# Cross-attention kernel: the second x behind the maxima of a pair, the third x's statistics later, one query projection ahead of the second value block, and a fourth pair scored in quarters

## The chip, the cores and the metric

One core of one Trainium2 chip. The metric is the device time of one execution in microseconds (us), median of three runs. Engines: PE is TensorE (matmuls), DVE is VectorE, ACT is ScalarE, POOL is GpSimd, SP is SyncE, which here only issues DMAs. Each engine works through its own instructions in order; between engines there are semaphores only.

## The reference, cut to what matters

x has 32 batch entries of 512 tokens by 512 features, the context 32 entries of 77 keys by 512. All is float32.

```python
xs = layernorm(x);  xc = layernorm(context)          # gamma, beta
q = xs @ Wq + bq;   k = xc @ Wk + bk;   v = xc @ Wv + bv   # 16 heads of 64
scores = einsum('bhqd,bhkd->bhqk', q, k) / 8
o = einsum('bhqk,bhkd->bhqd', softmax(scores), v)
out = o @ Wo + bo + x
```

## The kernel before, in words

**Two parts.** `project_context` (the first 240 us) splits the weights into a rounded part and a rest, computes keys and values of all 32 contexts and puts them in DRAM. `attend` then runs over the 32 batch entries. Every projection is three passes (`three_passes`, L38 to L40): high by high, high by low, low by high, each a matmul of 128 by 128 by 512; one projection of a 128-column block over the four feature chunks is 12 of them.

**A batch entry** is worked in eight pairs of heads, p = 0 to 7. For each pair PE projects the queries (`project_queries`), ACT adds the bias (`query`), PE computes scores, DVE takes the maxima over the keys (`maxima`, L892), ACT takes the exponentials and their sums (`exponentials`, L1015, eight of 128 by 77), DVE inverts the sums (`reciprocals`, L909), POOL multiplies (`divide`, L812) and DVE turns the block over (`transpose_probs`, L902). In step p PE does the projection of pair p and then the scores of pair p - 1; DVE does maxima and reciprocals of pair p - 1 and the transposition of pair p - 2. The values are weighed one batch entry later: `weigh_values` (L1115, 192 small matmuls) for pairs 0 to 3 in step 1 and for pairs 4 to 7 in step 2. ACT and DVE take each result out of PSUM as a high part (`output_high`, L1025) and a low part (`output_low`, L916, semaphore `o_lo`). The output projection follows in portions (`OUT_UNITS`) from step 3 on, into the banks from which the low parts were read.

**Two ways of scoring a pair.** `scores` (L1102) is four matmuls of 128 by 128 by 154, two token tiles to a bank; it waits for the exponentials of the pair before half by half (`exp_ready`). `scores_by_head` (L1085) is sixteen matmuls of 64 by 64 by 77, in the four quarters of the array, with one head to a bank; ahead of it `scores_may_begin` waits for both halves of the exponentials of the pair before, and that wait stands inside the query projection, ahead of its last chunk (three of 12 matmuls). `SPLIT_PAIRS = [0, 4, 3]` says how many pairs are scored by head: none in batch 0, four in batch 1, three in batches 2 to 31. A float32 matmul is two instructions in the trace, so that a pair has 8 or 32 of them.

**The next x** goes through DVE in small parts between the maxima: statistics (`x_statistics`, L136, and `x_aggregate`, L145), the inverse deviation on POOL (`x_inverse_deviation`, L152 and L154), `normalise_x` (L844), a block transposition (`turn_x`, L851), 16 DMAs that rearrange it (`shuffle_x` on SP), gamma and beta (`shift_x`, L857), rounding (`x_round`, L173), and the rest (`x_low`, L181, partly on POOL). The first query projection of the next batch entry waits for these parts chunk by chunk.

**The first two batch entries are written out apart from the loop** (`past` is 0 and 1; the loop over batches 2 to 30 has `past` 2). Batch 0 prepares the second x (x of batch 1), in `second_x(p)`: statistics in step 0, `x_normalise` in step 1, four PE transposes a chunk (`transpose_second_x`, L1157) in step 2, `shift_second_x` (L863) in steps 2 and 3, rounding in step 4, the low parts in steps 5 and 6. `second_x(p)` stands at the end of a step on DVE, behind the reciprocals. When the last low part is done SP loads the third x (x of batch 2) into the same buffer. Its statistics are taken in step 0 of batch 1, behind the reciprocals of pair 7 and ahead of the maxima of pair 0.

Of the kernel before, what the change touches and what calls it, by code (L numbers as in the profile page):

```python
# [640 lines left out]
def attend(nc, sem, sb, banks, g):  # L641
# [21 lines left out]
    with ExitStack() as st:  # L663
# [43 lines left out]
        x_blocks = x_n[:, :, :].rearrange("p t d -> p (t d)").rearrange("p (j t k) -> p t j k", t=QT, k=SQ)  # L707
        x_turned = x_in[:, :, :].rearrange("p t d -> p (t d)").rearrange("p (c r e) -> p c r e", c=DC, r=QUADS)

        SPLIT_PAIRS = [0, 4, 3]  # L710

        def by_head(past, p):

# [82 lines left out]
        def _(pool):  # L796
# [5 lines left out]
            def divide(b, p, heads):  # L802

                for h in range(2):
                    if heads:
                        pr = prob[:, p % 2, :, h, 0:KEYS]
                        rc = recip[:, p % 2, :, h]
                    else:
                        pr = prob[:, p % 2, 2 * h:2 * h + 2].rearrange("p t a k -> p (t a) k")[:, :, 0:KEYS]
                        rc = recip[:, p % 2, 2 * h:2 * h + 2].rearrange("p t a -> p (t a)")  # L810
                    pool.wait_ge(recip_ready, 2 * (PAIRS * b + p) + h + 1)
                    pool.tensor_tensor(pr, pr, rc[:, :, None].to_broadcast([P, 4, KEYS]), ALU.mult).then_inc(probs_ready, 1)  # L812
# [6 lines left out]
            def batch(b, past, last):  # L819
                if past >= 1:  # L820
                    divide(b - 1, 7, False)
                for p in range(1, PAIRS):
                    if p == 7 and past and not last:
                        x_low(pool, g, b + 1, range(DC // 2), x_split_g)
                    if p == 1 and not last:
                        x_inverse_deviation(pool, g, b + 1)
                    divide(b, p - 1, by_head(past, p - 1))
                    if p in (2, 3) and past >= 1:
                        residual(b - 1, [2 * p - 4, 2 * p - 3])

# [9 lines left out]
        def _(dve):  # L840
# [24 lines left out]

            def second_x(p):

                if p == 0:
                    x_statistics(nc, dve, g, 1, range(QT))
                    x_aggregate(nc, dve, g, 1)  # L870
                if p in (2, 3):
                    shift_second_x(2 * p - 4)
                    shift_second_x(2 * p - 3)
                if p == 4:
                    x_round(nc, dve, g, 1, range(DC))
                if p in (5, 6):
                    x_low(dve, g, 1, [2 * p - 10, 2 * p - 9], x_split_g if p == 5 else x_split_v)

            def copy_keys(b, part, used):

# [50 lines left out]
            def batch(b, past, last):  # L931
                for p in range(PAIRS):
# [8 lines left out]
                        x_low(dve, g, b + 1, [3], x_split_v)  # L941
                    if one:
                        maxima(*one, by_head(past, one[1]))
                    if two:
                        transpose_probs(*two, past == 0 or (past == 1 and p < 2))
                    if p == 1:
# [6 lines left out]
                    if p == 6 and past and not last:  # L953
                        dve.wait_ge(q_projected, PAIRS * (b + 1))
                        x_round(nc, dve, g, b + 1, range(DC))
                    if p == 1 and past == 0:
                        x_normalise(nc, dve, g, 1, range(QT))
                    if one:
                        reciprocals(*one, by_head(past, one[1]))
                    if p == 0 and past and not last:  # L960
                        x_statistics(nc, dve, g, b + 1, range(QT))
                    if p == 0 and past and not last:
                        x_aggregate(nc, dve, g, b + 1)
                    if p == 0 and past >= 2:
                        add_residual(b - 2, 3, False)
                    if p == 0 and past and not last:
                        normalise_x(b + 1, range(0, 2))
                    if p in (1, 2) and past >= 1:
                        output_low(b - 1, p - 1)
                    if p == 2 and past and not last:  # L970
                        normalise_x(b + 1, range(2, QT))
                    if p == 3 and past and not last:
                        turn_x(b + 1)
                    if past == 0:
                        second_x(p)
                    if p == 6 and past and not last:
                        x_low(dve, g, b + 1, [2], x_split_v)

# [72 lines left out]
        def _(pe):  # L1051
# [109 lines left out]
            def batch(b, past):  # L1161
                for p in range(PAIRS):
                    one = None if past == 0 and p < 1 else (b - (p < 1), (p - 1) % PAIRS)
                    if p < 7 and not (past == 0 and p == 0):
                        project_queries(b, p, past == 0, one if one and by_head(past, one[1]) else None)
                    if one and by_head(past, one[1]):
                        scores_by_head(one[1])
                    elif one:
                        scores(*one, past == 0)
                    if p == 2 and past == 0:  # L1170
                        for c in range(DC):
                            transpose_second_x(c)
                    if p in (1, 2) and past >= 1:
                        weigh_values(b - 1, p - 1, past == 1)
                    if p == 0 and past >= 2:
                        output(b - 2, OUT_UNITS[0])
                    if p >= 3 and past >= 1:
                        output(b - 1, OUT_UNITS[p])
                    if p == 6:
                        project_queries(b, 7, past == 0)  # L1180
# [46 lines left out]
```

## Time and profile before

| what | value |
|---|---|
| median of three runs | 2106.62 us (2105.91 to 2108.54) |
| the profiled execution, its own time | 2108.45 us |
| its span in the trace | 2106.1 us |
| granted TensorE clock, mean of the span | 0.998 |
| PE busy | 2083.1 us, 99% |
| DVE / ACT / POOL busy | 1281.8 / 1021.2 / 677.0 us |

Outside the span lie 2.35 us of the profiled execution. A row of the timeline gives the start in us from the span's start, the duration, the engine, the line, what is written and read, the number of instructions, and in brackets the idle time of the engine ahead of it with what ended it. Matmuls overlap: their pace is the distance of their starts, not their duration. Batch 0 of `attend` begins at some 240 us, batch 1 at some 276 us, batch 2 at some 338 us.

### The profile page before, as it was taken

The page shows a single profiled execution, that of the slowest core. Times are in us where ns is not written, and L with a number is a line of the kernel's source. Part 1 is how long each engine was busy: PE and PEld are TensorE (multiplying, and loading weights), DVE is VectorE, ACT ScalarE, POOL GpSimd, SP SyncE. Part 2 cuts the span into 40 slices and gives each one's busy share as a digit, 9 for nine tenths or more (in the row PEclk, how much of TensorE's full clock was granted, in tenths as well). Part 3 has the DMA queues.
Part 4 walks back from the last instruction along what each step waited for, and adds up shares of the span by engine and source line. Part 5 has one row for each costly group of instructions (what it writes and reads, how often), then busy time and mean ns, then how long its engine had stood idle before and what let it go on. Part 6 is the DMA issues. An engine that isn't in the chain of part 4 may idle for free.

```text
span 2106.1 us, 63218 instructions
## 1 busy us (share of the span) xinstructions
PE 2083.1 (99%) x23822; PEld 1747.2 (83%) x23822; DVE 1281.8 (61%) x2730; ACT 1021.2 (48%) x4737; POOL 677.0 (32%) x793
## 2 busy tenths in 40 slices
PE   8999989999999999999999999999999999999999
PEld 7888868888888888888888888888888888888887
DVE  7333566666666666666666666666666666666643
ACT  3322255544555555555544555555555554555552
POOL 2000233333333333333333333333333333333331
PEclk9999999999999999999999999999999999999999
DMA  7342334343343444444343433443343343434421
GB/s 265 130 140 99 99 78 105 93 104 92 97 101 93 105 110 103 100 101 104 91 110 85 103 95 99 105 110 101 100 103 98 97 105 85 108 88 101 110 64 56
DMA packets 184723, 217.54 MB, mean 103 GB/s; under 512 B 51376, under 2 KB 113840, under 8 KB 184688
## 3 DMA queue, kind: packets, MB, share of 16 engines
q1 hardware_dynamic: 176144, 196.89, 36.6%
q10 hardware_dynamic: 8544, 20.19, 2.5%
q8 instruction: 22, 0.36, 0.1%
q14 instruction: 13, 0.11, 0.0%
HBM read 131.81 MB, written 53.74 MB: 88 GB/s over the span
## 4 chain that ended last, share of the span: by engine, by line
PE 97%; DVE 1%; ACT 1%; DMA 1%; issue 0%; SPq 0%; POOL 0%; ACTq 0%; DVEq 0%
PE bank L38 26%; PE bank L40 25%; PE bank L39 25%; PE bank L1115 9%; PE bank L1102 8%; PE bank L1085 3%; ACT prob L1015 1%; DMA x_in<-in_x 1%; PE bank L550 0%; DVE x_stats L136 0%; DVE o_s L173 0%; DVE x_s L181 0%; PE bank L1157 0%; PE bank L610 0%; DMA spare<-in_ctx 0%
## 5 line engine op out<-in xcount | busy, mean ns | idle before, releaser
L812 POOL TENSOR_TENSOR prob<-prob,recip 128x308 f32<-128x308 f32 x512 | 384.8, 762 | 1103.9 <-DVE recip L909 1103.9
L1015 ACT ACTIVATE prob<-bank,neg_max 128x77 f32<-128x77 f32 x2048 | 632.2, 335 | 209.1 <-DVE neg_max L892 209.0
L1002 ACT ACTIVATE q_s<-bank,bq_c 128x512 f32<-128x512 f32 x256 | 176.2, 688 | 686.0 <-PE bank L40 665.4
L1015 ACT ACTIVATION_READ_ACCUMULATOR prob<-bank,neg_max 128x1 f32 x2048 | 439.9, 215 | 0.0
L38 PE MATMUL bank<-wo_s,o_s 128*128 128x512 f32 x1024 | 421.5, 412 | 0.0
L892 DVE TENSOR_REDUCE neg_max<-bank 128x4 f32<-128x308 f32 x512 | 232.6, 475 | 288.3 <-PE bank L1102 258.9
L40 PE MATMUL bank<-wo_s,o_s 128*128 128x512 f32 x1024 | 400.2, 391 | 0.0
L39 PE MATMUL bank<-wo_s,o_s 128*128 128x512 f32 x1024 | 399.8, 390 | 0.0
L38 PE MATMUL bank<-x_s,wq_s 128*128 128x512 f32 x992 | 394.0, 397 | 3.8 <-ACT prob L1015 3.8
L40 PE MATMUL bank<-x_s,wq_s 128*128 128x512 f32 x992 | 386.4, 390 | 0.0
L39 PE MATMUL bank<-x_s,wq_s 128*128 128x512 f32 x992 | 386.3, 389 | 0.0
L902 DVE STREAM_TRANSPOSE pT_s<-prob 128x768 f32<-128x768 f32 x256 | 247.9, 968 | 0.6 <-POOL prob L812 0.6
L38 PEld LDWEIGHTS bank<-x_s,wq_s 128*128 128x128 f32 x992 | 186.1, 188 | 52.0 <-issue 15.3
L40 PEld LDWEIGHTS bank<-wo_s,o_s 128*128 128x128 f32 x1024 | 192.2, 188 | 43.7
L38 PEld LDWEIGHTS bank<-wo_s,o_s 128*128 128x128 f32 x1024 | 192.4, 188 | 37.4 <-issue 0.3
L39 PEld LDWEIGHTS bank<-wo_s,o_s 128*128 128x128 f32 x1024 | 192.7, 188 | 34.3
L40 PEld LDWEIGHTS bank<-x_s,wq_s 128*128 128x128 f32 x992 | 186.2, 188 | 39.9
L39 PEld LDWEIGHTS bank<-x_s,wq_s 128*128 128x128 f32 x992 | 186.3, 188 | 36.9
L909 DVE RECIPROCAL recip<-sums 128x4 f32<-128x4 f32 x512 | 84.0, 174 | 199.6 <-ACT prob L1015 186.0
L1102 PEld LDWEIGHTS bank<-k_s,q_s 128*128 128x128 f32 x1296 | 187.8, 189 | 19.4 <-issue 4.2
L1102 PE MATMUL bank<-k_s,q_s 128*128 128x154 f32 x1296 | 197.3, 294 | 4.4 <-ACT prob L1015 4.4
L1115 PE MATMUL bank<-pT_s,v_r 32*64 32x128 f32 x12288 | 193.8, 274 | 3.7 <-issue 2.8
(93 smaller groups left out, 2234.1 us busy)
## 6 DMA issues: line engine op xcount, KB each, us to landing
v_r<-v_scratch SPq DMA_DIRECT2D x128, 256.0 KB
x_bo<-in_x SPq DMA_DIRECT2D x32, 1024.0 KB, 5.8
out<-o_out SPq DMA_DIRECT2D x128, 256.0 KB, 2.1
x_in<-in_x SPq DMA_DIRECT2D x124, 256.0 KB, 4.1
x_n<-x_in SPq DMA_DIRECT2D x480, 64.0 KB, 2.0
k_in<-k_scratch SPq DMA_DIRECT2D x32, 308.0 KB, 3.2
v_scratch<-spare ACTq DMA_DIRECT2D x19, 512.0 KB, 3.1
k_scratch<-spare ACTq DMA_DIRECT2D x32, 256.0 KB, 2.0
```

The costliest lines, as they stand in the source:

```text
L38: nc.tensor.matmul(out, s_hi, m_hi, start=first, stop=False)
L39: nc.tensor.matmul(out, s_hi, m_lo, start=False, stop=False)
L40: return nc.tensor.matmul(out, s_lo, m_hi, start=False, stop=last)
L812: pool.tensor_tensor(pr, pr, rc[:, :, None].to_broadcast([P, 4, KEYS]), ALU.mult).then_inc(probs_ready, 1)
L892: nc.vector.tensor_reduce(neg_max[:, p % 2, :, h] if heads else neg_max[:, p % 2, 2 * h:2 * h + 2, :].rearrange("p t a -> p (t a)"), ps_s[ ...
L902: nc.vector.transpose(pT_s[:, p].rearrange("p t a k -> p (t a k)"), prob[:, p % 2].rearrange("p t a k -> p (t a k)")).then_inc(probs_trans ...
L909: nc.vector.reciprocal(recip[:, *part], sums[:, *part]).then_inc(recip_ready, 1)
L1002: nc.scalar.activation(q_s[:, p % 2, :].rearrange("d (t q i) -> d q t i", t=QT, q=QUADS), ps_proj[p % 2][:, :].rearrange("d (q t i) -> d q ...
L1015: last = nc.scalar.activation(prob[:, p % 2, t, a, 0:KEYS], ps_s[h][:, n * KEYS:(n + 1) * KEYS], ACT.Exp, bias=neg_max[:, p % 2, t, a:a + ...
L1085: mm = nc.tensor.matmul(ps_s[a][toks, t * KEYS:(t + 1) * KEYS], query_tile(p, t)[head, toks], k_s[head, p, cols], start=True, stop=True)
L1102: mm = nc.tensor.matmul(ps_s[h][:, (t % 2) * W2:(t % 2 + 1) * W2], query_tile(p, t), k_s[:, p, :], start=True, stop=True)
L1115: mm = nc.tensor.matmul(banks[q][a * DH:(a + 1) * DH, s * P:(s + 1) * P].rearrange("d (t i) -> d t i", t=QT), v_r[rows, j, p, a, :], pT_s[ ...
```

## The change

Five things. (1) The third entry of `SPLIT_PAIRS` goes from 3 to 4: pair 3 is scored by head in batches 2 to 31. (2) In batch 0 the steps of `second_x` go one step later and stand directly behind the maxima instead of behind the reciprocals: statistics in step 1, normalising in step 2, PE's transposes in step 3, all four shifts in step 4, rounding in step 5, low parts in steps 6 and 7. (3) In batch 1 the statistics of the third x go from step 0 to step 1, behind `output_low`, and all of `normalise_x` to step 2; POOL takes the inverse deviation behind the division of pair 0 instead of ahead of it. (4) In batch 1 PE projects the queries of pair 3 in step 2, behind the scores of pair 1 and ahead of the second `weigh_values`, with the waits of `scores_may_begin` for pair 2 ahead of its last chunk. (5) The loop keeps its order; only its conditions are rewritten.

```diff
-        SPLIT_PAIRS = [0, 4, 3]
+        SPLIT_PAIRS = [0, 4, 4]
@@ gpsimd, batch
-                    if p == 1 and not last:
+                    if p == 1 and past != 1 and not last:
                         x_inverse_deviation(pool, g, b + 1)
                     divide(b, p - 1, by_head(past, p - 1))
+                    if p == 1 and past == 1:
+                        x_inverse_deviation(pool, g, b + 1)
@@ vector, second_x
-                if p == 0:
+                if p == 1:
                     x_statistics(nc, dve, g, 1, range(QT))
                     x_aggregate(nc, dve, g, 1)
-                if p in (2, 3):
-                    shift_second_x(2 * p - 4)
-                    shift_second_x(2 * p - 3)
+                if p == 2:
+                    x_normalise(nc, dve, g, 1, range(QT))
                 if p == 4:
+                    for c in range(DC):
+                        shift_second_x(c)
+                if p == 5:
                     x_round(nc, dve, g, 1, range(DC))
-                if p in (5, 6):
-                    x_low(dve, g, 1, [2 * p - 10, 2 * p - 9], x_split_g if p == 5 else x_split_v)
+                if p in (6, 7):
+                    x_low(dve, g, 1, [2 * p - 12, 2 * p - 11], x_split_g if p == 6 else x_split_v)
@@ vector, batch
                         maxima(*one, by_head(past, one[1]))
+                    if past == 0:
+                        second_x(p)
                     if two:
                         transpose_probs(*two, past == 0 or (past == 1 and p < 2))
...
-                    if p == 1 and past == 0:
-                        x_normalise(nc, dve, g, 1, range(QT))
                     if one:
                         reciprocals(*one, by_head(past, one[1]))
-                    if p == 0 and past and not last:
+                    if p == 0 and past >= 2 and not last:
                         x_statistics(nc, dve, g, b + 1, range(QT))
-                    if p == 0 and past and not last:
                         x_aggregate(nc, dve, g, b + 1)
                     if p == 0 and past >= 2:
                         add_residual(b - 2, 3, False)
-                    if p == 0 and past and not last:
+                    if p == 0 and past >= 2 and not last:
                         normalise_x(b + 1, range(0, 2))
                     if p in (1, 2) and past >= 1:
                         output_low(b - 1, p - 1)
+                    if p == 1 and past == 1:
+                        x_statistics(nc, dve, g, b + 1, range(QT))
+                        x_aggregate(nc, dve, g, b + 1)
+                    if p == 2 and past == 1:
+                        normalise_x(b + 1, range(0, 2))
                     if p == 2 and past and not last:
                         normalise_x(b + 1, range(2, QT))
                     if p == 3 and past and not last:
                         turn_x(b + 1)
-                    if past == 0:
-                        second_x(p)
@@ tensor, batch
-                    if p < 7 and not (past == 0 and p == 0):
+                    if p < 7 and not (past == 0 and p == 0) and not (past == 1 and p == 3):
                         project_queries(b, p, past == 0, one if one and by_head(past, one[1]) else None)
...
-                    if p == 2 and past == 0:
+                    if p == 3 and past == 0:
                         for c in range(DC):
                             transpose_second_x(c)
+                    if p == 2 and past == 1:
+                        project_queries(b, 3, False, (b, 2) if by_head(past, 2) else None)
                     if p in (1, 2) and past >= 1:
                         weigh_values(b - 1, p - 1, past == 1)
```

## Rows read from the trace of the kernel before

**Rows 1.** The page, busy time, share and instructions of each engine

```profile
PE 2083.1 (99%) x23822; PEld 1747.2 (83%) x23822; DVE 1281.8 (61%) x2730; ACT 1021.2 (48%) x4737; POOL 677.0 (32%) x793
```

**Rows 2.** Windows: length, busy PE, PEld, DVE, ACT, POOL, granted clock, DMA

```profile
245.00:255.00 10.00, 7.94 (x38) 6.84 (x37) 8.69 (x25) 5.70 (x33) 4.05 (x6) 0.83 0.77 126
...
295.00:305.00 10.00, 9.07 (x237) 7.85 (x234) 5.91 (x12) 5.79 (x23) 3.88 (x4) 0.67 0.27 60
```

**Rows 3.** Timeline of PE in batch 0, steps 1 to 3

```profile
243.05 1.21 PE L1102 MATMUL bank<-k_s,q_s 128*128 128x154 f32 x8
243.99 0.50 PE L38 MATMUL bank<-o_s,wq_s 128*128 128x512 f32 x1
...
248.69 0.76 PE L1102 MATMUL bank<-k_s,q_s 128*128 128x154 f32 x4 [1.68 <-ACT prob L1015]
249.82 0.87 PE L1102 MATMUL bank<-k_s,q_s 128*128 128x154 f32 x4 [0.37 <-ACT prob L1015]
250.48 3.54 PE L1157 MATMUL bank<-ident,x_n 128*128 128x128 f32 x16
253.76 0.50 PE L38 MATMUL bank<-o_s,wq_s 128*128 128x512 f32 x1
...
256.63 1.21 PE L1102 MATMUL bank<-k_s,q_s 128*128 128x154 f32 x8
```

**Rows 4.** Timeline of DVE in batch 0

```profile
243.80 2.47 DVE L136 BATCH_NORM_STATS2 x_stats<-x_in 128x6 f32<-128x512 f32 x4 [1.11 <-DMA x_in<-in_x]
...
246.66 0.83 DVE L892 TENSOR_REDUCE neg_max<-bank 128x4 f32<-128x308 f32 x2
...
260.61 1.50 DVE L863 TENSOR_SCALAR x_in<-bank,gam,bet 128x512 f32<-128x512 f32 x2
...
275.30 1.77 DVE L181 TENSOR_TENSOR x_s<-x_in,x_s 128x512 fp32r<-128x512 f32 x2
276.99 0.85 DVE L892 TENSOR_REDUCE neg_max<-bank 128x4 f32<-128x308 f32 x2
277.77 0.96 DVE L902 STREAM_TRANSPOSE pT_s<-prob 128x768 f32<-128x768 f32 x1
```

**Rows 5.** Timeline of DVE in batch 1

```profile
285.12 2.47 DVE L136 BATCH_NORM_STATS2 x_stats<-x_in 128x6 f32<-128x512 f32 x4 [1.57 <-DMA x_in<-in_x]
...
290.39 0.86 DVE L892 TENSOR_REDUCE neg_max<-bank 128x4 f32<-128x308 f32 x2
...
294.04 2.48 DVE L916 TENSOR_TENSOR o_s<-bank,o_s 128x512 fp32r<-128x512 f32 x4 [0.31 <-ACT o_s L1025]
...
305.03 0.99 DVE L844 TENSOR_SCALAR x_n<-x_in,x_mv,x_rstd 128x512 f32<-128x512 f32 x2
...
324.47 1.00 DVE L857 TENSOR_SCALAR x_in<-x_n,gam,bet 128x512 f32<-128x512 f32 x2 [3.02 <-DMA x_n<-x_in]
```

**Rows 6.** Timeline of PE in batch 1, steps 1 to 2

```profile
285.04 2.98 PE L1115 MATMUL bank<-pT_s,v_r 32*64 32x128 f32 x192
...
293.66 0.47 PE L38 MATMUL bank<-x_s,wq_s 128*128 128x512 f32 x1 [3.38 <-ACT prob L1015]
...
296.58 5.29 PE L1115 MATMUL bank<-pT_s,v_r 32*64 32x128 f32 x192 [0.93 <-DVE o_s L916]
```

**Rows 7.** Timeline of PE: scores of pairs 2 and 4, batches 1 and 2

```profile
304.77 0.77 PE L1085 MATMUL bank<-k_s,q_s 64*64 64x77 f32 x32
...
318.84 1.21 PE L1102 MATMUL bank<-k_s,q_s 128*128 128x154 f32 x8
...
364.20 0.76 PE L1085 MATMUL bank<-k_s,q_s 64*64 64x77 f32 x32
...
378.40 0.81 PE L1102 MATMUL bank<-k_s,q_s 128*128 128x154 f32 x5
```

**Rows 8.** Timeline of DVE, batch 14: second reciprocals of pair 2

```profile
1059.49 0.18 DVE L909 RECIPROCAL recip<-sums 128x4 f32<-128x4 f32 x1 [1.05 <-ACT prob L1015]
```

**Rows 9.** Timeline of PE, batch 14: last chunk of pair 4's query projection

```profile
1061.22 0.39 PE L38 MATMUL bank<-x_s,wq_s 128*128 128x512 f32 x1
```

## The prediction

> **What bounds the kernel now.** I read the page's busy shares first: PE is busy 99% of the span, DVE 61% [rows 1]. So time goes only where PE's own work is less or where PE idles. In batches 2 to 31 the timeline of PE repeats itself to 0.1 us with hardly an idle row, so there only PE's instructions count. Then I took the windows and looked for a low clock: it is 0.83 in 245 to 255 us and 0.67 in 295 to 305 us [rows 2], that is, some 3.4 us and 6.6 us at 1.2 GHz instead of 2.4, both in batches 0 and 1. The timeline of PE there shows why time is lost: 1.68 and 0.37 us idle for the exponentials in step 2, and 16 transposes that take 3.28 us to the next start [rows 3]; then 3.38 us idle for the exponentials of batch 1's pair 0, 0.93 us for the low parts, and a value block that takes 5.29 us where its twin took 2.98 [rows 6]. The timeline of DVE shows who was late: in batch 0 the statistics stand ahead of the first maxima, and later a pair of low parts does [rows 4]; in batch 1 the statistics wait for the third x and hold the maxima up to 290.39, though the scores were there at 285.1 [rows 5, 6].
>
> **Prices.** One query projection: 2.87 us (253.76 to 256.63); scores as a whole 0.94 (243.05 to 243.99) [rows 3]. From the start of maxima to PE's restart on the first half of exponentials 2.03 us (246.66 to 248.69), on the second 3.16 (to 249.82), on both by head 3.27 (290.39 to 293.66) [rows 3 to 6]. The maxima can begin 0.7 to 0.8 us behind the start of scores (estimate from the 0.76 that scores by head last [rows 7]). Statistics with the aggregate 2.86 (243.80 to 246.66), maxima 0.85, a shift 0.75, a low part 0.85, a transposition 0.9 to 0.96 [rows 4]; the four low parts of the output 2.48, normalising 0.5 each [rows 5]. The remaining small items of a step on DVE (key copies, reciprocals) I take at 0.2 to 0.8 us.
>
> **Batch 0.** The first maxima start at 243.8 instead of 246.66, and PE goes on with the scores of pair 1 at 243.99 + 2.87 = 246.86, without the idle 1.68. The statistics now run behind these maxima, to 247.6; the maxima of pair 1 start at 248.7 (1.1 late), the second half of its exponentials is there at 251.9, so the scores of pair 2 stall 0.7 us, then the transposes follow (1.64 us, half of 3.28, with the clock up) to 254.2. The two waits for x that used to stand behind the reciprocals now lie under ACT's eight exponentials. DVE's steps are then: step 4 (maxima, four shifts, transposition) 4.9 us, step 5 (rounding and a key copy) 4.2, steps 6 and 7 3.6, against PE's 3.8. The maxima of pairs 4, 5, 6 fall at 262.7, 267.0, 270.6; PE stalls 0.7 and 0.9 us ahead of the second halves of scores 5 and 6, and 0.3 us for the last two low parts. PE's scores of pair 7 begin at 273.95, where they began at 279.0: 5.1 us ahead. The third x is asked for when the last low part is done, at 273.2 instead of 277.1 [rows 4], and by the 8.0 us that this took before (277.1 to 285.12 [rows 4, 5]) is there at 281.2.
>
> **Batch 1.** Exponentials of pair 7: 274.7 + 3.2 = 277.9; PE has been waiting 0.8 us ahead of the last chunk; scores of pair 0 at 278.75, first value block 279.45 to 282.35. The maxima of pair 0 start at 279.55, no longer behind the statistics, so PE's next wait (last chunk of pair 1, at 284.4) is met at 282.8: the idle 3.38 us goes. What is late next: DVE does the low parts from 283.35 to 285.8 and then the statistics to 288.65, and the maxima of pair 1, whose scores are there at 286.1, start only then. Their exponentials end at 291.9. PE runs the moved projection of pair 3 from 286.0 and stands ahead of its last chunk at 288.1, with the value block queued behind that wait: 3.8 us idle (3.3 if I take the short ends of the prices). So the stall is not removed but goes from pair 0 to pair 1, with the second value block behind it. The block ends at 295.6, scores of pair 2 at 296.4; PE waits 0.7 us for the first low part, puts out five units to 300.65; DVE normalises all four tiles (now in one piece, 2.0 us) and starts the maxima at 300.65 too, so the next last chunk waits 1.2 us. Scores of pair 3 start at 304.75, those of pair 4 7.0 us later at 311.75, where they were at 318.84 [rows 7]: 7.1 us ahead; with the short ends of the prices 7.7. I take **7.4**.
>
> Two corrections. Behind the 3.38 us idle before, the clock was low for two stretches and the value block took 2.3 us more [rows 2, 6]. The new stall is as long, but what follows it has one short idle place less (the 0.93), so I count one stretch of 3.4 us at half clock, 1.7 us lost, and since part of it may fall into the idle time, **1.5**. With none it is 0, with two it is 2.4. And the turning of the third x comes 5.3 us earlier (it follows the maxima of pair 2, at 300.65 against 306.0 behind the normalising [rows 5]) against PE's 7.4, and its DMAs already end a wait of 3.02 us on DVE [rows 5]: maxima of pair 5 about 1.3 us late, of which PE feels 0.1 to 0.3, **0.1**. Early part: 7.4 - 1.5 - 0.1 = **5.8 us**.
>
> **The move of projection 3 taken alone.** With the value block first PE would do 2.9 us of work in the stall, and the block's low parts would be done earlier; by the same chain pair 2's scores would start some 3 us sooner. So I count the move as a loss of about 3 us inside the 7.4; its other end is a gain of up to 0.9 us where the low parts come late, as they did at 296.58 [rows 6].
>
> **Quarters for pair 3.** The same work lies between the scores of pair 2 and of pair 4 in batch 1, where pair 3 is already by head, and in batch 2, where it isn't: 318.84 - 304.77 = 14.07 against 378.40 - 364.20 = 14.20 us [rows 7]. So 0.13 us a batch, 30 batches: **3.9 us**. The added wait, for both halves of the exponentials of pair 2 ahead of the last chunk of projection 4, has cover: the second reciprocals of pair 2, which wait for the same exponentials, start at 1059.49, PE reaches that chunk at 1061.22 [rows 8, 9]: 1.7 us. Queued behind it on PE are three matmuls and the scores; nobody else waits. Maxima of pair 3 come at most 0.2 us later, which the 3 us of slack to scores 4 takes.
>
> The page TensorEngine Tiling (Array Packing) of the Trainium skill, section Performance Considerations with the table of theoretical speedup, gives up to twice the rate to operands of 64; by it the 0.94 us of scores would become 0.47, thirty times 0.47 is 14 us, and the kernel would come out near 2087 us. Its Key Properties speak against the change: each change of tiling mode drains the engine. The rows agree with that in sign, as 0.13 us is what is left of the 0.47.
>
> **Sum.** 5.8 + 3.9 = 9.7 us. The profiled execution took 2108.45 us (span 2106.1 and 2.35 around it) and would take 2098.75; it lies 1.8 us over the median, so I set the same 9.7 us against the median: 2106.62 - 9.7 = **2096.9 us**.
>
> **Rivals.**
> (A) The new stall leaves the clock up, or is hidden in part: 7.7 + 3.9 = 11.6, 2095.0 us. For it: idle times of up to 0.9 us in batch 0 left the clock up. Against it: 3.38 us did not [rows 2, 6].
> (B) Two low stretches, as before: 7.4 - 2.4 - 0.1 + 3.9 = 8.8, and if the low parts come late with them another 1 us: 2098.8 us.
> (C) The quarters give nothing in the loop, because a changed phase of DVE's work eats the 0.13: 5.8 only, 2100.8 us. Against it: batch 1's 14.07.
> (D) Batch 1's stalls grow until the early part is worth nothing (the moved projection blocks the value block, which blocks low parts, normalising, turning and the DMAs of x): 3.9 only, 2102.7 us.
> (E) Slower. The wait for pair 2's exponentials inside projection 4, in 30 batches. It decides once those exponentials come over 1.7 us later than now; each us beyond costs 30 us, so 2.2 us late would be -9.7 + 15, 2111.9 us. Against it: nothing that DVE or ACT does in steps 1 to 3 of the loop is changed.
> (F) The full rate of quarters by theory, 2087 us.
>
> **How the numbers follow.** Forecast 0.50, A 0.18, B 0.12, C 0.08, D 0.08, E 0.03, F 0.01. A measurement of this kernel tells 0.2% (4.2 us) from no change. Forecast, A, B, F and most of C are faster by more (5.8 us in C): 0.87. D and the rest are within it: 0.10. E is slower: 0.03. The range takes in forecast, A and B with about a us on either side for my chain of prices and for the median's own spread, and C: 2093.8 to 2100.8 us.
>
> **What would show it.** In the changed trace: no idle row near 248 us on PE; scores of batch 0's pair 7 near 274; statistics of the third x near 286 and the maxima of batch 1's pair 1 directly behind them; a stall of 3 to 4 us on PE ahead of projection 3's last chunk near 288, for exponentials, and a low clock in one stretch behind it; scores of batch 1's pair 4 near 313 (311.75 and the low stretch); 14.07 us from the scores of pair 2 to those of pair 4 in every batch, and 3008 + 30 x 32 = 3968 instructions of scores by head. The forecast is wrong if the statistics end ahead of 287, if PE's stall in batch 1 is under 2 us, or if an idle row for exponentials appears in every batch at projection 4.

## The result and the profile after

| | median of 5 | span of the profiled execution |
|---|---|---|
| before | 2106.04 us (2105.91 to 2108.54) | 2106.1 us |
| after | 2097.32 us (2096.0 to 2099.64) | 2097.8 us |

The ratio is 0.9958, 95% interval 0.9943 to 0.9973. Between the medians that is 8.7 us less, by the interval 5.7 to 12.0 us. Forecast was 2096.9, range 2093.8 to 2100.8. The profiled execution itself took 2099.64 us where 2098.75 was forecast.

The page, busy times and instructions of the changed kernel, answering to [rows 1]:

```profile
PE 2076.7 (99%) x24542; PEld 1730.6 (82%) x24542; DVE 1278.2 (61%) x2730; ACT 1021.8 (49%) x4737; POOL 676.8 (32%) x793
```

PE has 720 matmul instructions more (24 in each of 30 batches) and is busy 6.4 us less.

The timeline of PE of the changed kernel, batch 1 and then scores of pairs 2 and 4 of batch 2 (answering to [rows 6, 7]; L1091 is scoring by head, L1108 scoring as a whole, L1121 the value block):

```profile
284.90 0.76 PE L1091 MATMUL bank<-k_s,q_s 64*64 64x77 f32 x32
...
291.30 0.77 PE L38 MATMUL bank<-x_s,wq_s 128*128 128x512 f32 x1 [3.33 <-ACT prob L1021]
...
292.85 5.09 PE L1121 MATMUL bank<-pT_s,v_r 32*64 32x128 f32 x192
297.87 0.94 PE L1091 MATMUL bank<-k_s,q_s 64*64 64x77 f32 x32
299.44 0.50 PE L38 MATMUL bank<-wo_s,o_s 128*128 128x512 f32 x1 [0.64 <-DVE o_s L920]
...
306.19 0.47 PE L38 MATMUL bank<-x_s,wq_s 128*128 128x512 f32 x1 [1.00 <-ACT prob L1021]
307.05 0.77 PE L1091 MATMUL bank<-k_s,q_s 64*64 64x77 f32 x32
...
314.02 1.21 PE L1108 MATMUL bank<-k_s,q_s 128*128 128x154 f32 x8
...
359.68 0.76 PE L1091 MATMUL bank<-k_s,q_s 64*64 64x77 f32 x32
...
373.75 1.21 PE L1108 MATMUL bank<-k_s,q_s 128*128 128x154 f32 x8
```

Two things are to be seen. In batch 2 the scores of pair 4 begin 373.75 - 359.68 = 14.07 us behind those of pair 2, where it was 14.20 [rows 7]. And in batch 1 the stall of 3.38 us [rows 6] is not gone; it stands, with 3.33 us, ahead of the last chunk of the moved projection 3, and the value block behind it takes 5.09 us, where it took 5.29 [rows 6]. Scores of pair 4 are 318.84 - 314.02 = 4.82 us ahead [rows 7].

The timeline of DVE of the changed kernel (answering to [rows 4, 5]; L896 are the maxima, L136 the statistics, L920 the low parts of the output):

```profile
243.69 1.00 DVE L896 TENSOR_REDUCE neg_max<-bank 128x4 f32<-128x308 f32 x2 [1.08 <-PE bank L1108]
244.72 2.47 DVE L136 BATCH_NORM_STATS2 x_stats<-x_in 128x6 f32<-128x512 f32 x4
...
282.80 2.48 DVE L920 TENSOR_TENSOR o_s<-bank,o_s 128x512 fp32r<-128x512 f32 x4 [0.31 <-ACT o_s L1031]
285.20 2.46 DVE L136 BATCH_NORM_STATS2 x_stats<-x_in 128x6 f32<-128x512 f32 x4
...
288.05 0.83 DVE L896 TENSOR_REDUCE neg_max<-bank 128x4 f32<-128x308 f32 x2
```

The second x's statistics now run behind the first maxima; the third x's run from 285.20, and the maxima of pair 1, whose scores were there at 285.7, start behind them at 288.05.

Windows of the changed kernel (columns as in [rows 2]):

```profile
245.00:255.00 10.00, 9.63 (x58) 8.29 (x57) 9.24 (x25) 7.23 (x41) 4.22 (x6) 1.00 0.84 141
...
285.00:295.00 10.00, 6.67 (x124) 5.11 (x132) 5.09 (x15) 3.25 (x17) 5.07 (x6) 0.78 0.01 2
...
290.00:291.00 1.00, 0.00 (x0) 0.00 (x0) 0.14 (x1) 1.00 (x8) 0.70 (x1) 0.82 0.00 0
...
295.00:305.00 10.00, 9.36 (x184) 7.90 (x168) 6.12 (x12) 4.15 (x16) 0.00 (x0) 0.88 0.61 121
```

The low clock of batch 0 is gone (1.00 where 0.83 stood). That of batch 1 is there: 0.22 and 0.12 of ten us are lost, 3.4 us together, thus 6.8 us at 1.2 GHz. It begins inside the stall, 0.7 us before PE goes on at 291.30 (0.82 in the us from 290), so that part of it costs nothing.

### The profile page after: what moved, and what is told of

The parts are those of the page before. It is cut to its first block, busy times and chain, and to the rows that moved or that the text cites. A ratio compares the mean times of both kernels' runs of the same rounds, so it can differ in the third digit from the quotient of the medians.

```text
span 2097.8 us, 64658 instructions
## 1 busy us (share of the span) xinstructions
PE 2076.7 (99%) x24542; PEld 1730.6 (82%) x24542; DVE 1278.2 (61%) x2730; ACT 1021.8 (49%) x4737; POOL 676.8 (32%) x793
## 4 chain that ended last, share of the span: by engine, by line
PE 86%; DVE 1%; ACT 1%; issue 0%; ACTq 0%; DVEq 0%
PE bank L38 23%; PE bank L39 22%; PE bank L40 22%; PE bank L1121 9%; PE bank L1108 6%; PE bank L1091 4%; ACT prob L1021 1%; DVE o_s L920 0%; DVE x_stats L136 0%; DVE neg_max L896 0%; DVE x_in L865 0%; ACT o_s L1031 0%; DVE x_n L846 0%; DVE pT_s L906 0%; PE bank L1163 0%
## 5 line engine op out<-in xcount | busy, mean ns | idle before, releaser
L896 DVE TENSOR_REDUCE neg_max<-bank 128x4 f32<-128x308 f32 x512 | 229.2, 473 | 279.6 <-PE bank L1108 219.4
L1121 PE MATMUL bank<-pT_s,v_r 32*64 32x128 f32 x12288 | 193.8, 274 | 2.9 <-issue 2.9
L1121 PEld LDWEIGHTS bank<-pT_s,v_r 32*64 32x64 f32 x12288 | 177.9, 131 | 10.0 <-issue 4.7
L920 DVE TENSOR_TENSOR o_s<-bank,o_s 128x512 fp32r<-128x512 f32 x256 | 158.9, 682 | 40.8 <-ACT o_s L1031 40.8
```

Of the source, the lines that this page charges most:

```text
L896: nc.vector.tensor_reduce(neg_max[:, p % 2, :, h] if heads else neg_max[:, p % 2, 2 * h:2 * h + 2, :].rearrange("p t a -> p (t a)"), ps_s[ ...
L920: nc.vector.tensor_tensor(o_s[:, 1, pairs, toks], ps_o[q][:, :].rearrange("d (m s) -> d m s", m=HP), o_s[:, 0, pairs, toks].bitcast(F32), ...
L1121: mm = nc.tensor.matmul(banks[q][a * DH:(a + 1) * DH, s * P:(s + 1) * P].rearrange("d (t i) -> d t i", t=QT), v_r[rows, j, p, a, :], pT_s[ ...
```

## The experiments

Each was timed in turn with the kernel before on its chip; three chips were used, so the ratio to the kernel before is what compares variants of different groups. The short name in front is that of the run.

**1. Quarters alone** (`quarters_only`).

```diff
 (kernel before)
-        SPLIT_PAIRS = [0, 4, 3]
+        SPLIT_PAIRS = [0, 4, 4]
```

> The kernel before with SPLIT_PAIRS = [0, 4, 4] and nothing else. Theory (the quarters are worth 0.13 us a batch, and nothing in the early part depends on them): scores of pair 2 to scores of pair 4 take 14.07 us in every batch instead of 14.20, batches are 57.43 us apart instead of 57.56, and the time falls by 30 x 0.135 = 4.0 us, from 2106.0 to 2102.0. Rival (the quarters pay only together with the new early part, which sets the phase of DVE's work in the loop): no change, 2106.0, with an idle row on PE at projection 4.

Measured: 2104.15 us against 2107.18 before, ratio 0.9984 (0.9975 to 0.9993). From the scores of pair 2 to those of pair 4 it is 14.07 us in every batch of the loop. The scores that open batch 31 begin 1608.8 us behind those of batch 3, which makes 28 batches of 57.46 us, against 57.56 before and 57.43 in the changed kernel. So the 0.13 us of the pair itself is there, and in this execution some 0.03 a batch is given back elsewhere. There is no idle row at projection 4. The theory holds; its size is 3.0 to 4.0 us.

**2. The second x alone** (`second_x_only`). The kernel before with the new `second_x`, called behind the maxima, and PE's transposes in step 3; nothing of the rest.

```diff
 (kernel before)
+                    if past == 0:
+                        second_x(p)
                     if two:
                         transpose_probs(*two, past == 0 or (past == 1 and p < 2))
...
```

> The kernel before with the second x's work alone moved behind the maxima and one step later (batch 0); the third x's statistics stay in step 0 of batch 1, projection 3 stays behind the second value block, three pairs by head in the loop. Theory (batch 0 gives some 5 us, and without the rest of the change batch 1 keeps its old stall for the third x's statistics, which comes earlier as the third x is asked for earlier): scores of pair 7 of batch 0 at 273.5, statistics of the third x at 280.6, maxima of batch 1's pair 0 at 285.8 instead of 290.39, so 4.6 us gained and the same low clock behind the stall: 2101.4. Rival (the later statistics and the moved projection are what brings the early gain): less than 2 us gained, 2104 or more.

Measured: 2103.35 us against 2107.18, ratio 0.9984 (0.9975 to 0.9993), span 2101.5. The timeline of PE of this variant (L1085 by head, L1102 whole, L1115 value block):

```profile
289.02 0.47 PE L38 MATMUL bank<-x_s,wq_s 128*128 128x512 f32 x1 [4.72 <-ACT prob L1015]
290.07 1.31 PE L1085 MATMUL bank<-k_s,q_s 64*64 64x77 f32 x32
291.94 5.08 PE L1115 MATMUL bank<-pT_s,v_r 32*64 32x128 f32 x192 [0.57 <-DVE o_s L918]
...
313.97 1.21 PE L1102 MATMUL bank<-k_s,q_s 128*128 128x154 f32 x8
```

Scores of batch 1's pair 4 begin at 313.97, in the changed kernel at 314.02. So batch 0 brings all of the 4.8 us, and the two changes of batch 1 together bring nothing in these two executions, both of which had a low clock behind the stall. The rival falls. The forecast of 4.6 us is met in this trace (318.84 - 313.97 = 4.87), less so between the medians (3.8). What batch 1's changes bring where the clock stays up, experiment 6 shows.

**3. Projection 3 back behind the value block** (`no_move`).

```diff
 (changed kernel)
-                    if p < 7 and not (past == 0 and p == 0) and not (past == 1 and p == 3):
+                    if p < 7 and not (past == 0 and p == 0):
...
-                    if p == 2 and past == 1:
-                        project_queries(b, 3, False, (b, 2) if by_head(past, 2) else None)
```

> The changed kernel with projection 3 of batch 1 back in step 3, behind the second value block. Theory (the move holds the value block behind the wait for pair 1's exponentials and so loses time): the block runs from 285.6 to 288.6 inside the stall, the stall shrinks from 3.33 to some 0.5 us and leaves the clock up, scores of pair 2 begin at 292.2 instead of 297.87 and scores of pair 3 at 300.4 instead of 307.05; 6 to 6.7 us faster than the changed kernel, 2091. Rival (the move covers a wait for the low parts, as the diff's words on it suggest): the block waits for o_lo, and the time is the changed kernel's or 1 to 2 us worse, 2097 to 2099.

Measured: 2092.56 us against 2107.18, ratio 0.9928 (0.9914 to 0.9941), all five executions between 2092.39 and 2094.23. The timeline of PE of this variant:

```profile
284.91 0.76 PE L1091 MATMUL bank<-k_s,q_s 64*64 64x77 f32 x32
285.60 3.12 PE L1121 MATMUL bank<-pT_s,v_r 32*64 32x128 f32 x192
...
291.31 0.47 PE L38 MATMUL bank<-x_s,wq_s 128*128 128x512 f32 x1 [0.32 <-ACT prob L1021]
292.17 0.76 PE L1091 MATMUL bank<-k_s,q_s 64*64 64x77 f32 x32
...
300.35 0.77 PE L1091 MATMUL bank<-k_s,q_s 64*64 64x77 f32 x32
```

The exponentials come at the same time (291.31 against 291.30), but PE does the value block while it waits: the idle time is 0.32 us instead of 3.33, the clock stays up, and pair 3's scores are 6.7 us earlier than in the changed kernel. The block never waits for `o_lo`, so the rival, that the move covers such a wait, falls. With one part of the change taken out, this is as fast as any version of the whole computation that was timed.

**4. The third x's statistics behind the maxima of pair 1** (`stats_behind_maxima`).

```diff
 (changed kernel, vector)
                         transpose_probs(*two, past == 0 or (past == 1 and p < 2))
+                    if p == 2 and past == 1:
+                        x_statistics(nc, dve, g, b + 1, range(QT))
+                        x_aggregate(nc, dve, g, b + 1)
...
-                    if p == 1 and past == 1:
-                        x_statistics(nc, dve, g, b + 1, range(QT))
-                        x_aggregate(nc, dve, g, b + 1)
```

> The changed kernel with the third x's statistics taken in step 2 behind the maxima of batch 1's pair 1 (and the transposition of pair 0), ahead of the reciprocals, instead of in step 1 ahead of these maxima; projection 3 stays moved. Theory (the statistics, 2.85 us, are what makes pair 1's exponentials late): maxima of pair 1 at 285.7 instead of 288.05, PE's stall at projection 3 falls from 3.33 to 1.2 us and the clock stays at 2.4 GHz, the value block takes 2.9 us instead of 5.1, scores of pair 3 at 302 instead of 307.05: 5 us faster than the changed kernel, 2092. Rival (the stall is set by the exponentials and the query of ACT, not by the statistics): stall and time as in the changed kernel, 2097.

Measured: 2093.89 us against 2107.18, ratio 0.9936 (0.9923 to 0.995). The timeline of PE of this variant:

```profile
284.61 0.77 PE L1091 MATMUL bank<-k_s,q_s 64*64 64x77 f32 x32
...
288.69 0.47 PE L38 MATMUL bank<-x_s,wq_s 128*128 128x512 f32 x1 [1.02 <-ACT prob L1021]
289.55 2.98 PE L1121 MATMUL bank<-pT_s,v_r 32*64 32x128 f32 x192
...
301.56 0.77 PE L1091 MATMUL bank<-k_s,q_s 64*64 64x77 f32 x32
```

The stall shrinks to 1.02 us, the clock stays up, the block takes 2.98 us. So the statistics ahead of the maxima make the exponentials late, and with the move they make up 2.3 of the 3.3 us of the stall. One of the five executions was slower (2096.18 us, mean clock 0.999), so the clock was low for a while in that one.

**5. Both** (`stats_behind_no_move`). Experiments 3 and 4 together.

> The changed kernel with both edits: the third x's statistics behind the maxima of pair 1, and projection 3 of batch 1 behind the value block. Theory (each takes away a different part of one chain: the statistics hold the maxima 2.3 us, the move holds value block, low parts, normalising and the maxima of pair 2): scores of pair 2 at 291.5, maxima of pair 2 at 294.8, scores of pair 3 at 298.9, so 1.4 us before the variant with the move alone undone, and 8 us faster than the changed kernel. Rival (both only free PE of the same stall, which is gone after either): the time of the better of the two, no more than 0.3 us below it.

Measured: 2092.78 us against 2106.99, ratio 0.9931 (0.9917 to 0.9945), the time of experiment 3. Scores of pair 3 begin at 301.05, against 300.35 in experiment 3. Of this difference 0.36 us is there from batch 0 on, so they come 0.3 us later and not 1.4 us earlier, as I had worked out. The timeline of DVE, first of this variant, then of experiment 3, shows where they went:

```profile
290.71 2.45 DVE L920 TENSOR_TENSOR o_s<-bank,o_s 128x512 fp32r<-128x512 f32 x4
293.09 3.90 DVE L846 TENSOR_SCALAR x_n<-x_in,x_mv,x_rstd 128x512 f32<-128x512 f32 x4
296.91 0.85 DVE L896 TENSOR_REDUCE neg_max<-bank 128x4 f32<-128x308 f32 x2
```

```profile
291.68 2.48 DVE L920 TENSOR_TENSOR o_s<-bank,o_s 128x512 fp32r<-128x512 f32 x4 [0.31 <-ACT o_s L1031]
294.08 2.23 DVE L846 TENSOR_SCALAR x_n<-x_in,x_mv,x_rstd 128x512 f32<-128x512 f32 x4
296.23 0.85 DVE L896 TENSOR_REDUCE neg_max<-bank 128x4 f32<-128x308 f32 x2
```

DVE begins the normalising a us earlier and takes 3.90 us for the same four instructions instead of 2.23, because it now falls on POOL's residual additions (the last section has the rows). The time is what the rival forecast, but theory and rival are not told apart by this: the chain is shorter by its order and longer by the slower instructions.

**6. The changed kernel again** (`after_again`).

> The changed kernel unchanged, so that the variants have it on the same chip. Every theory: some 8.5 to 9.5 us under the kernel before. With the theory that the low clock behind batch 1's stall comes in one or in two stretches of 3.4 us or not at all, from one execution to the next, single times should spread over 3.5 us.

Measured: 2098.37 us against 2106.99, ratio 0.9959 (0.9945 to 0.9972). The profiled execution took 2096.71 us. Its timeline of PE:

```profile
291.45 0.47 PE L38 MATMUL bank<-x_s,wq_s 128*128 128x512 f32 x1 [3.34 <-ACT prob L1021]
292.31 2.98 PE L1121 MATMUL bank<-pT_s,v_r 32*64 32x128 f32 x192
...
304.32 0.77 PE L1091 MATMUL bank<-k_s,q_s 64*64 64x77 f32 x32
```

The same kernel, the same stall of 3.34 us, and this time the clock stays at 2.4 GHz: chunk and block take 3.8 us where they took 6.6, and pair 3 begins at 304.32 instead of 307.05. The spans are 2094.8 and 2097.8 us. The times follow the mean granted clock in all ten executions of the changed kernel: at 1.000 2096.0, 2096.6 and 2096.7 us, at 0.999 2097.3, 2097.8 and 2098.4, at 0.998 2098.9 to 2099.6. They spread over 3.6 us, as forecast, but without gaps, so they do not show the steps of none, one and two stretches: only two executions were traced, one with 6.8 us of low clock in batch 1 and one with none.

**7. The stall filled** (`filled_stall`).

```diff
 (changed kernel, project_queries)
                     if score and c == DC - 1:
+                        if type(b) is int and b == 1 and p == 3:
+                            pe.wait_ge(q_ready, PAIRS * b + 3)
+                            for _ in range(14):
+                                nc.tensor.matmul(ps_proj[0][:, :], wq_s[:, 0, 0, 0:P], x_s[:, 0, 0, :], start=True, stop=True)
                         scores_may_begin(*score)
```

> The changed kernel with 14 extra matmuls of 128 by 512 in batch 1, put between the third and the last chunk of projection 3, into the other projection bank, which nobody reads; they are work that the result doesn't need. They last 14 x 0.227 = 3.2 us, just under the idle 3.33. Theory (of what batch 1's stall costs, some 2.8 us is the low clock behind it and not the wait): no idle row, clock at 2.4 GHz throughout batch 1, last chunk 0.68 us instead of 1.55 and value block 2.9 instead of 5.09, scores of pair 3 at 304.2 instead of 307.05, 2.8 us faster than the changed kernel though it does more. Rival (the slow block is slow for another reason, such as DMA traffic or the waits of the array's small tiles): block still 5.1 us and the time unchanged.

Measured: 2101.26 us against 2106.99, ratio 0.9972 (0.9962 to 0.9983): 2.9 us slower than the changed kernel, against both theories. Its profiled execution (2098.6 us) has no low clock in batch 1 and a block of 2.98 us, pair 3 at 304.09. But so had experiment 6 without any filling, so this trace doesn't show that the filling did it; and of eight executions only two have a mean clock of 1.000. Even these two, at 2098.60 and 2098.66 us, are some 2 us slower than the changed kernel at full clock. At the end of the kernel PE stands 1.56 us for issue (it waits for nothing that the profile shows, here for its instructions) in the last value blocks, where experiment 6 has 1.06, and then 1.75 us for low parts, where it has none. That accounts for the 1.9 us between the two spans, not for the 2.9 between the medians. Why the low parts come late at the end, and where the clock was low in the other six, is open. The experiment decides nothing on the clock.

**8. Six pairs by head** (`six_pairs`).

```diff
 (changed kernel)
-        SPLIT_PAIRS = [0, 4, 4]
+        SPLIT_PAIRS = [0, 6, 6]
```

> The changed kernel with SPLIT_PAIRS = [0, 6, 6]: pairs 4 and 5 by head too, in batches 1 to 31. Theory (each pair by head is worth 0.13 us as long as the wait for both halves of the exponentials ahead of the last chunk is covered): batches 57.16 us apart instead of 57.43, 31 x 2 x 0.133 = 8.2 us faster than the changed kernel. Rival (in steps 6 and 7 the way is shorter, 4.47 us from the scores of pair 5 to those of pair 6, and DVE is busy with the next x; maxima and exponentials of pair 5 come both at once and late): an idle row on PE ahead of the scores of pair 6 of 0.3 us or more in every batch, and less than 4 us gained or a loss.

Measured: 2306.0 us against 2106.99, ratio 1.0962 (1.094 to 1.0984). Neither theory had this. The row of its page on the queue of instructions (packets, MB, share of the DMA engines):

```profile
q8 instruction: 284, 4.65, 0.9%
```

Its waits (who waited for what: us in total, times, longest):

```profile
PEld bank L1121 <- issue: 111.3, 34, 4.4
PE bank L1121 <- issue: 102.6, 31, 4.2
```

Its timeline of PE in the first value block of batch 14:

```profile
1122.10 0.47 PE L1121 MATMUL bank<-pT_s,v_r 32*64 32x128 f32 x14 [3.04 <-issue]
```

The queue that brings instructions moved 284 packets, 4.65 MB; in the kernels before and after it moved 22 packets, 0.36 MB. In every batch of the loop PE stands in the first value block for instructions, and in most of them the mean clock is below 1.00. Batch 1, which is outside the loop, has its 0.12 to 0.13 us a pair: from the scores of pair 3 to those of pair 6 it takes 18.39 us, where the changed kernel needs 18.64.

**9. Five pairs** (`five_pairs_no_move`). The kernel of experiment 3 with `SPLIT_PAIRS = [0, 5, 5]`.

> The variant with projection 3 not moved (2092.6), with SPLIT_PAIRS = [0, 5, 5], so five pairs by head in batches 1 to 31. A batch of the loop then has 760 matmul instructions on PE, where three pairs had 712, four 736 and six 784. Theory A (the loop with six pairs is slow because its instructions no longer stay where PE reads them, and must be fetched by DMA in every pass; the limit lies somewhere between 736 and 784): either no fetches, 22 packets of instructions, batches 57.30 us apart and 2092.6 - 4.1 = 2088.5, or fetches as with six, over 100 packets and 2200 us or more; nothing in between. Rival B (six pairs are slow because the exponentials of pair 5 come late for pair 6): pair 5 is now scored as a whole, so 2088.5 and few packets whatever the instructions.

Measured: 2094.58 us against 2106.36, ratio 0.994 (0.9927 to 0.9954), 22 packets of instructions. The loop is as the first branch of Theory A and Rival B both say: batches are 57.31 us apart, 57.46 in experiment 3. But the time is not 2088.5. The timeline of PE behind the loop:

```profile
2061.55 1.43 PE L1121 MATMUL bank<-pT_s,v_r 32*64 32x128 f32 x34 [3.85 <-issue]
```

The window there (columns as in [rows 2]):

```profile
2055.00:2065.00 10.00, 6.15 (x233) 5.18 (x217) 3.02 (x5) 2.06 (x4) 2.94 (x3) 0.75 0.45 134
```

On leaving the loop PE waits 3.85 us for instructions, where experiment 3 waits 1.69, and the clock falls (0.75). One execution with a mean clock of 1.000 took 2090.82; the other four, at 0.998, 2094.2 to 2095.1. In the two traces the last scores of batch 31 come 4.6 us earlier than in experiment 3, and the spans end 0.1 us apart: the 4 us of the loop are given back at its end.

**10 and 11. Six pairs in shorter code** (`short_four`, `short_six`). Experiment 3 with the third key block left out of `weigh_values`, once with four and once with six pairs by head. Both leave out the last 13 of the 77 keys, so they stand for the timing of shorter code only.

```diff
-                    for j in range(KB):
+                    for j in range(KB - 1):
...
-                                    start=j == 0, stop=j == KB - 1)
+                                    start=j == 0, stop=j == KB - 2)
```

> Only to be compared with short_six. The variant with projection 3 not moved and four pairs by head, in which weigh_values leaves out the third block of keys (the last 13 of 77) in all batches: 128 matmul instructions a batch fewer, 608 instead of 736. A third of the two value blocks' 5.9 us a batch goes: 32 x 1.95 = 62 us less, 2030.

> short_four with SPLIT_PAIRS = [0, 6, 6]: the third block of keys is left out here too, 656 matmul instructions a batch, under the 712 of the kernel before. Theory A (six pairs are slow because of the length of the loop's code alone): 22 packets of instructions, and 8.2 us faster than short_four, as each of two pairs gives 0.13 us in 31 batches: 2022. Rival B (the wait for both halves of pair 5's exponentials costs in steps 6 and 7): slower than short_four by 100 us or more, an idle row for ACT ahead of pair 6's scores.

Measured: 2053.06 and 2046.33 us, 6.7 us apart, with 19 and 20 packets of instructions. Batches are 56.23 and 56.02 us apart: 0.11 us a pair. So six pairs are faster once the code is short, and the length of the loop's code is what made experiment 8 slow; Rival B falls. The level of both was misjudged, by 23 and 24 us. The waits of `short_four` show most of it:

```profile
PE bank L1121 <- DVE o_s L920: 15.7, 31, 0.5
```

The shorter first block lets PE arrive early at the second one, which then waits in each batch for the low parts: 15.7 us in all. The rest of the 23 us is not accounted for.

## Why the prediction was right, and where it was not

**Quarters.** 3.9 us was forecast from 14.07 against 14.20 [rows 7]. The changed kernel has 14.07 in batch 2, its batches are 0.13 us shorter, and from the first scores of batch 3, which are 4.65 us ahead of the kernel before, to the last scores of batch 31, which are 8.50 ahead, 3.85 us are gained. Experiment 1 gives 3.0 us between the medians. The added wait has its cover. Rival C falls, and so does rival F: the 0.47 us of the theoretical speedup are nowhere, not even in batch 1 with six pairs. What eats the rest of the 0.47 no run shows.

**Batch 0.** Forecast: scores of pair 7 at 273.95, found 273.49. Both the low clock and the idle 1.68 us are gone, as said. The waits that I put into this chain were too long: PE stands 0.37 us ahead of the second halves of the scores of pairs 2 and 5, where I had 0.7. Experiment 2 shows that this part alone carries the early gain of the profiled execution; where the clock stays up, the changed kernel is 2.7 us further ahead (313.97 against 311.26 in experiment 6).

**The stall moves.** Forecast: statistics from 285.8, PE standing ahead of projection 3's last chunk from 288.1 to 291.9, idle 3.3 to 3.8 us, found 285.20 and 3.33 us up to 291.30. The 0.7 us for the first low part is 0.64, the 1.2 us ahead of projection 4's last chunk 1.00. At full clock, in experiment 6, the first is not there (PE stands 0.95 us for issue within the scores of pair 2 instead), and the second is 0.51. Experiments 3 and 4 show that both causes named, the statistics ahead of the maxima and the value block behind the wait, are causes.

**The clock is the term that was mis-sized.** I counted one stretch, 1.5 us, as the likeliest. The profiled execution lost 2.7 us to it at pair 3 (307.05 against 304.32 of experiment 6), as rival B had it; experiment 6's lost nothing, as rival A had it. At full clock the early gain is 318.84 - 311.26 = 7.6 us (311.26 is pair 4 in experiment 6), where I had 7.1 to 7.7. In the profiled execution it is 4.8 us, where the sum had 5.8. So A and B are no rivals but other executions of the same kernel, and neither of the two traced ones shows the one stretch that the sum counts. That the forecast lies 0.4 us from the median is in part luck: 1.5 us happens to stand for a mixture of executions that lose between nothing and 2.7 us. The rule I used, that what comes behind the new stall is denser than before, decided nothing. What decides whether the clock falls behind such a stall is open.

**The move** was put at a loss of about 3 us. At full clock it is 304.32 - 300.35 = 4.0 us, of which 0.1 is an earlier start; the later low parts and normalising hold back pair 2's maxima too. Where the clock falls behind the stall, which without the move is short, it is 6.7 us. Between the medians the variants stand at 0.9928 and 0.9959 of the kernel before: 6.5 us. I had the mechanism and priced it too low because I kept the clock in another term.

**Rivals D and E.** D falls: the early part is worth 4.8 us even with the low clock. E falls: no batch of the loop shows an idle row at projection 4.

**The late third x** (0.1 forecast): from the scores of pair 6 to those of pair 7 of batch 1 it takes 10.10 us, where the kernel before takes 9.91: 0.19 us.

## What to carry to other kernels

When work is moved off one wait, follow the engine to the next wait in order: here a 3.4 us stall came back, with the same length, one pair later. A wait ahead of the last part of an operation holds everything queued behind it, so independent work belongs in front of it: putting the value block first was worth 6.5 us. In a loop that TensorE bounds, count the instructions of its body before splitting its work into smaller matmuls, and read the instruction queue's packets on the page. A single execution can differ from the next by some us, through the clock alone, so a stretch that the clock touches needs more than one trace.

## What the runs showed of the hardware

**Code length.** A loop body of 760 matmul instructions on PE (with as many weight loads) brought 22 packets of instructions for the whole kernel, as many as the shorter ones. With 784 it was 284 packets and an idle place in every pass, and the kernel took 207.6 us more than the changed one (2306.0 against 2098.37), 6.9 in each of the 30 passes (on PE the loop runs over batches 2 to 31); low clock is part of that. So the edge lies between 760 and 784 in this loop. Behind the loop PE stands for issue too: 1.06 to 1.69 us with four pairs (experiments 6 and 3), 3.85 with five. The page Runtime: NRT & Kernel Launch of the Trainium skill, section Instruction fetch mechanics, has it that a taken branch to a target outside the window that is held forces a fetch before execution goes on. The packets of experiment 8 agree; but the longest idle place in its batch 14, 3.04 us, stands in the first value block, 15 us behind the scores with which the batch begins, and not at the branch, so the trace does not show the branch as its cause.

**Clock.** The same stall, 3.33 and 3.34 us, brought 6.8 us at 1.2 GHz in one execution and none in another. A stall of 1.02 us left the clock up in the profiled execution of experiment 4, as did 0.32 us in experiment 3, where the mean clock is 1.000 in all five. A stall that is made short can save twice, by itself and by the clock behind it.

**DVE beside POOL.** The same four normalising instructions took 3.90 us in experiment 5, where POOL's residual additions ran at the same time, 2.23 in experiment 3, where POOL was busy for 0.56 us of it, and 1.91 in the changed kernel. The windows over them, first of experiment 5, then of the changed kernel (columns as in [rows 2]):

```profile
293.10:297.00 3.90, 3.90 (x21) 3.21 (x18) 3.90 (x6) 0.07 (x1) 3.15 (x3) 1.00 0.93 175
```

```profile
301.00:303.00 2.00, 2.00 (x11) 1.63 (x10) 2.00 (x6) 0.00 (x0) 0.00 (x0) 1.00 1.01 193
```

The additions on POOL in experiment 5, from its timeline, and then the four instructions of DVE by themselves (shortest, middle and longest in ns):

```profile
293.34 2.91 POOL L800 TENSOR_TENSOR x_bo<-x_bo,bo_b 128x512 f32<-128x512 f32 x2
```

```profile
L846 DVE TENSOR_SCALAR x_n<-x_in,x_mv,x_rstd x4: 535/1044/1518, 293.1 to 296.5; 128x512 f32<-128x512 f32 x4
```

The DMAs were as dense in both kernels (0.93 and 1.01 of their time); what differs is POOL, busy 3.15 of 3.90 us in one and not at all in the other. Within experiment 5 the instruction from 295.02, beside the additions, took 1.51 us, and the one from 296.45, behind their end at 296.25, 0.54. So the rows put the doubling of DVE's time down to POOL. The page SBUF — State Buffer of the Trainium skill, section SBUF: two separate sides, says that of the engines only VectorE and GpSimd share ports, an exclusive lock for which a VectorE instruction in a two-port mode and a GpSimd instruction contend: the one that starts first holds it for its whole instruction. DMA goes through other ports by that section. The windows agree, as far as they tell; in which mode the normalising ran they do not show.
